# A two-layer transformer kernel: reordered row stage, biases moved to GpSimd, V copies moved to ScalarE

**Profile.** One profiled execution on the slowest core, in us unless ns is written; L12 is line 12 of the kernel. 1 busy time (PEld: TensorE's weight loads), 2 busy tenths in 40 slices (PEclk: granted clock), 3 DMA queues, 4 the chain that ended last, 5 costly groups with the idle time before them and its releaser, 6 DMA issues. The chain is left out here.

```text
span 2415.4 us, 43089 instructions; the slowest of 8 cores (2397.8 to 2415.4 us)
## 1 busy us (share of the span) xinstructions
PE 2077.0 (86%) x13024; PEld 812.4 (34%) x13024; DVE 1899.4 (79%) x2585; ACT 1549.8 (64%) x1948; POOL 371.5 (15%) x312
## 2 busy tenths in 40 slices
PE   3489999999998399989999999998874998989998
PEld 1243333333322134432333222222332444444444
DVE  4769999999999368756676999992565788888876
ACT  1239999999999234438888888888553333333332
POOL 1000000000000000002222333331321222222221
PEclk9899999999999799999999999999897999999999
DMA  9360222022100922213323563432774010001010
GB/s 181 112 131 1 44 44 44 2 43 43 35 1 1 122 70 82 76 51 79 83 75 93 124 140 114 114 106 54 234 222 110 18 36 28 26 36 36 20 35 27
DMA packets 119132, 174.66 MB, mean 72 GB/s; under 512 B 71392, under 2 KB 75488, under 8 KB 118768
## 3 DMA queue, kind: packets, MB, share of 16 engines
q1 hardware_dynamic: 79584, 148.84, 21.0%
q0 software_dynamic: 39328, 23.08, 7.0%
HBM read 136.11 MB, written 44.70 MB: 75 GB/s over the span
## 5 line engine op out<-in xcount | busy, mean ns | idle before, releaser
L588 DVE TENSOR_TENSOR a_msk<-a_psS,a_emask 128x1024 f32<-128x1024 f32 x512 | 588.9, 1216 | 33.4 <-ACT a_ebf L675 18.2
L675 ACT ACTIVATE a_ebf<-a_msk 128x1024 bf16<-128x1024 f32 x512 | 523.4, 1050 | 30.7 <-DVE a_msk L588 12.7
L680 ACT ACTIVATE a_ebf<-a_psS 128x1024 bf16<-128x1024 f32 x512 | 503.0, 1027 | 47.5 <-PE a_psS L751 38.3
L750 PE MATMUL a_psS<-a_qb,a_kb 64*128 64x512 bf16 x1024 | 393.9, 385 | 70.4 <-ACT a_ebf L680 41.6
L761 PE MATMUL a_pA<-a_ebf,c_v_all 128*64 128x512 bf16 x1024 | 397.6, 388 | 17.1 <-ACT a_ebf L675 16.6
L762 PE MATMUL a_pA<-a_ebf,c_v_all 128*64 128x512 bf16 x1024 | 399.1, 390 | 0.0
L751 PE MATMUL a_psS<-a_qb,a_kb 64*128 64x512 bf16 x1024 | 397.3, 388 | 0.0
L767 PE MATMUL a_pB<-a_ebf,c_ones 128*64 128x512 bf16 x1024 | 391.7, 383 | 0.0
L766 PE MATMUL a_pB<-a_ebf,c_ones 128*64 128x512 bf16 x1024 | 389.9, 381 | 0.9 <-ACT a_lsum L664 0.4
L720 PE MATMUL a_pj<-c_u_fm,c_wqk 128*64 128x512 bf16 x960 | 333.2, 395 | 15.9 <-ACT a_kb L627 4.5
L722 PE MATMUL a_pj<-c_u_fm,c_wqk 128*64 128x512 bf16 x960 | 334.9, 396 | 0.0
(11 more groups left out here) (164 smaller groups left out, 3225.5 us busy)
## 6 DMA issues: line engine op xcount, KB each, us to landing
xs<-r_xt SPq DMA_DIRECT2D x32, 512.0 KB, 3.0
a_emask<-a_gtab SPq DMA_DIRECT2D x16, 992.0 KB, 10.4
p_wch<-f_wd SPq DMA_DIRECT2D x32, 352.0 KB, 4.1
p_wch<-f_wg SPq DMA_DIRECT2D x22, 512.0 KB, 5.0
p_wch<-f_wu SPq DMA_DIRECT2D x22, 512.0 KB, 4.6
r_xt<-x SPq DMA_DIRECT2D x16, 512.0 KB, 4.2
r_xt<-xs SPq DMA_DIRECT2D x16, 512.0 KB, 4.3
f_xt<-xs SPq DMA_DIRECT2D x16, 512.0 KB, 3.6
```

The lines of the kernel that those rows point to most:

```text
L588: v.tensor_tensor(m3, p3, e3, ALU.mult).then_inc(mk, 1)
L675: s.activation(out=ebf[g % NE][:], in_=msk[g % NM][:], func=AF.Exp).then_inc(ex, 1)
L680: s.activation(out=ebf[g % NE][:], in_=psS[g % 2][:], func=AF.Exp, scale=np.float32(0.125)).then_inc(ex, 1)
L750: pe.matmul(psS[g % 2][:, 0:512], k[0:64, ksl], q[0:64, qsl], start=True, stop=True, tile_position=(0, 0))
```

**Starting point.**

| what | before |
|---|---|
| measured time, median of 3 | 2413.43 us (2411.59 to 2418.66) |
| profiled execution's own time | 2417.27 us |
| its span, slowest core | 2415.4 us (fastest core 2397.8) |
| busy: PE / DVE / ACT / POOL | 2077.0 / 1899.4 / 1549.8 / 371.5 us |
| first V matmul; first Q/K matmul of layer 0 | 33.12 us; 154.67 us |
| `rows0`: first load issued; first Q/K matmul of layer 1 | 796.97 us; 1066.26 us |

**Task.**

```
x = x + attention0(layernorm(x))   # scores times a decay mask per head, 16 heads of 64
x = x + ffn0(layernorm(x))         # one 1024x1024 linear with bias; input and weight
                                   # rounded to FP6 in blocks of 32
x = x + attention1(layernorm(x))   # plain softmax attention, then a layer norm of
                                   # (input + output) with gamma and beta
x = x + ffn1(layernorm(x))         # gate, up, down (2816 wide); inputs and weights FP4
```

**Modification.** Opening of layer 0: V is copied from PSUM by ScalarE without its bias, VectorE adds the table halves one tile later and takes four preparation steps per tile instead of six, and TensorE transposes three tiles ahead of the V projection. GpSimd waits for two normalised tiles before it loads Q/K weights, and prepares the FFN weight before the second pair's weights. V's bias is added to the weighted mean, by GpSimd in layer 0 and by VectorE in layer 1. `rows0`: FFN weight loaded during the last head pair, both biases added to x by GpSimd, five x buffers, V copied by ScalarE, next tile's output sum and norm ahead of a tile's FFN sum, and the block scale of the FP6 rounding in two operations with tensors of constants.

```diff
@@ heads, GpSimd
+        def bias(b):
+            ...
+            g.wait_ge(at, b + 1)
+            g.tensor_scalar(attn[:, (b // 4) * T + (b % 4) * 512:(b // 4) * T + (b % 4 + 1) * 512], mean[:],
+                            bv[:, b // 4:b // 4 + 1], None, ALU.add).then_inc(biased, 1)
...
+            if hp == 0 and layer == 0:
+                g.wait_ge(u_s, 2)
+            if hp == 1 and layer == 0:
+                prep.sync_units(g, 0, len(prep.units))
+            if layer == 0:
+                for b in range(max(4 * hp - 12, 0), max(4 * hp - 8, 0)):
+                    bias(b)
             if hp == 2 and layer == 0:
-                prep.sync_units(g, 0, len(prep.units))
@@ heads, SyncE
+            prep.sync_end(sp)
+            sp.wait_ge(mk, 64 * (NHP - 1))
+            for c in range(NC):
+                sp.dma_start(out=cm.wf[:, c * D:(c + 1) * D], in_=prep.units[0][1].ap()[:, c * 128:(c + 1) * 128],
+                             transpose=True).then_inc(cm.wf_in, 16)
@@ heads, VectorE
-                if t >= 2:
-                    v_copy(t - 2)
...
-                if 7 <= t < 11:
-                    table(t - 7)
-                if t >= 3:
-                    advance(units, 6)
-            v_copy(NT - 2)
-            v_copy(NT - 1)
+                if 8 <= t < 12:
+                    table(t - 8)
+                if t >= 4:
+                    advance(units, 4)
...
         def weigh(b):
             v.wait_ge(rc, b + 1)
-            v.tensor_mul(attn[:, (b // 4) * T + (b % 4) * 512:(b // 4) * T + (b % 4 + 1) * 512],
-                         pA[b % 2][:], rec[:]).then_inc(at, 1)
+            if b:
+                v.wait_ge(biased, b)
+            v.tensor_mul(mean[:], pA[b % 2][:], rec[:]).then_inc(at, 1)
+            if layer == 1:
+                v.wait_ge(at, b + 1)
+                v.tensor_scalar(attn[:, (b // 4) * T + (b % 4) * 512:(b // 4) * T + (b % 4 + 1) * 512], mean[:],
+                                bv[:, b // 4:b // 4 + 1], None, ALU.add).then_inc(biased, 1)
@@ heads, ScalarE
+        def v_copy(t):
+            s.wait_ge(vp, t + 1)
+            s.activation(out=v_all[:, t * D:(t + 1) * D], in_=psS[t % 2][:], func=AF.Identity,
+                         bias=np.float32(0.0)).then_inc(ve, 1)
@@ heads, TensorE
-            transposes(0)
-            for t in range(NT):
-                if t + 1 < NT:
-                    transposes(t + 1)
-                v_project(t)
+            for t in range(NT + 3):
+                if t < NT:
+                    transposes(t)
+                if t >= 3:
+                    v_project(t - 3)
@@ rows0, GpSimd
+        def out_bias(t):
+            g.wait_ge(x_in[t % NX], 16 * (t // NX + 1))
+            g.tensor_tensor(xt[t % NX][:], xt[t % NX][:], bob[:], ALU.add).then_inc(xo, 1)
+
+        def ffn_bias(t):
+            g.wait_ge(ua, t + 1)
+            g.tensor_tensor(xt[t % NX][:], xt[t % NX][:], fbb[:], ALU.add).then_inc(xf, 1)
@@ rows0, VectorE
+        out_add(0)
+        for t in range(NT + 1):
             if t < NT:
                 quant(t)
...
+            if t + 1 < NT:
+                out_add(t + 1)
+            if t:
+                ffn_add(t - 1)
@@ rows0, ScalarE
+        u(0)
+        for t in range(NT + 3):
+            if 3 <= t:
+                k = t - 3
+                s.wait_ge(vm, k + 1)
+                s.activation(out=v_all[:, k * D:(k + 1) * D], in_=pv[:], func=AF.Copy).then_inc(vc, 1)
...
+            if t + 1 < NT:
+                u(t + 1)
@@ rows0, TensorE
             for g in range(NHP):
-                pe.matmul(po[:, fsl], attn[:, g * T + t * 128:g * T + (t + 1) * 128],
-                          wo[:, g * D + fs * 512:g * D + (fs + 1) * 512], start=(g == 0), stop=False)
-            inst = pe.matmul(po[:, fsl], ones[0:1, :], cm.bo[0][0:1, fsl], start=False, stop=True)
+                inst = pe.matmul(po[:, fsl], attn[:, g * T + t * 128:g * T + (t + 1) * 128],
+                                 wo[:, g * D + fs * 512:g * D + (fs + 1) * 512], start=(g == 0), stop=(g == NHP - 1))
...
-                    inst = pe.matmul(pf[:, fsl], ones[0:1, :], fbr[0:1, fsl], start=False, stop=True)
```

More of the change, by code:

```diff
@@ L69, in __init__ @@
         self.lst = sp("lst", [128, NT * 16], F32)
-        self.bo = [sp(f"bo{i}", [1, D], BF16) for i in range(2)]
+        self.bo = sp("bo", [1, D], BF16)
         sp.at = SB_LOW + 8192
@@ L76, in __init__ @@
         self.rest = sp.at
+        self.wf = Space(nc, "c_", self.rest)("wf", [128, NC * D], BF16)
+        self.wf_in = nc.alloc_semaphore("first_ffn_weight_in")
+        self.bo_in = nc.alloc_semaphore("bo_row_in")
         self.wo_at = SB_END - NC * D * 2
@@ L82, in __init__ @@
         self.bn = Tally(nc, "half_statistics")
-        self.x_in = [nc.alloc_semaphore(f"x_in{i}") for i in range(4)]
-        self.x_st = [nc.alloc_semaphore(f"x_stored{i}") for i in range(4)]
+        self.x_in = [nc.alloc_semaphore(f"x_in{i}") for i in range(5)]
+        self.x_st = [nc.alloc_semaphore(f"x_stored{i}") for i in range(5)]
         self.wdT = [Space(nc, "c_", DN_AT)("wd0", [128, ND * D], BF16),
@@ L380, in heads @@
     attn, u_fm, v_all, wqk, eye, ones, epsb = cm.attn, cm.u_fm, cm.v_all, cm.wqk, cm.eye, cm.ones, cm.epsb
-    bq, bk = sb("bq", [128, NC], F32), sb("bk", [128, NC], F32)
+    if layer == 0:
+        emask = [sb(f"emask{i}", [128, 2 * 4096], F16) for i in range(2)]
+    bq, bk, bv = [sb(n, [128, NC], F32) for n in ("bq", "bk", "bv")]
     qkb = [[sb(f"{n}b{i}", [128, T], BF16) for i in range(2)] for n in "qk"]
@@ L385, in heads @@
         assert sb.at + 2 * 512 * 4 <= DN2_AT
-    lsum, rec = sb("lsum", [128, 512], F32), sb("rec", [128, 512], F32)
+    lsum, rec, mean = [sb(n, [128, 512], F32) for n in ("lsum", "rec", "mean")]
     if layer == 0:
@@ L389, in heads @@
         msk = [sb(f"msk{i}", [128, 1024], F32) for i in range(NM)]
-        emask = [sb(f"emask{i}", [128, 2 * 4096], F16) for i in range(2)]
         dm = sb("dm", [16, 8], F32)
@@ L427, in gpsimd_heads @@
     def gpsimd_heads(g):
+        def bias(b):
+            if b == 0:
+                g.wait_ge(c_in, 48)
+            g.wait_ge(at, b + 1)
+            g.tensor_scalar(attn[:, (b // 4) * T + (b % 4) * 512:(b // 4) * T + (b % 4 + 1) * 512], mean[:],
+                            bv[:, b // 4:b // 4 + 1], None, ALU.add).then_inc(biased, 1)
         if layer == 0:
@@ L447, in gpsimd_heads @@
                             [:, :, hp * 128:(hp + 1) * 128]).then_inc(w_in[hp % 2], 16)
+        if layer == 0:
+            for b in range(20, 32):
+                bias(b)
         if layer == 1:
@@ L478, in sync_heads @@
         sp.dma_start(out=bk[:], in_=dram["bk_pc"].ap()).then_inc(c_in, 16)
+        sp.dma_start(out=bv[:], in_=dram["bv_pc"].ap()).then_inc(c_in, 16)
         if layer == 0:
@@ L591, in vector_heads @@
         else:
-            v.wait_ge(c_in, 32)
+            v.wait_ge(c_in, 48)
             for i in range(8):
@@ L642, in scalar_heads @@
             rstd(0)
-            for t in range(NT):
+            for t in range(NT + 4):
                 if t + 1 < NT:
                     rstd(t + 1)
-                u_copy(t)
+                if t < NT:
+                    u_copy(t)
+                if t >= 4:
+                    v_copy(t - 4)
                 if t == 4:
@@ L656, in scalar_heads @@
                     table(t - 7)
-        s.wait_ge(c_in, 32)
+        s.wait_ge(c_in, 48)
         if layer == 0:
@@ L799, in rows0 @@
     attn, u_fm, v_all, eye, ones, wo = cm.attn, cm.u_fm, cm.v_all, cm.eye, cm.ones, cm.wo[0]
-    wf, wv = sb("wf", [128, NC * D], BF16), sb("wv", [128, NC * D], BF16)
-    bvb = sb("bvb", [128, D], F32)
-    fbr = sb("fbr", [1, D], BF16)
+    NX = 5
+    sb.at += 2 * NC * D
+    wf, wv = cm.wf, sb("wv", [128, NC * D], BF16)
+    bob, fbb = sb("bob", [128, D], F32), sb("fbb", [128, D], F32)
+    qmul, qeps = sb("qmul", [128, 32], F32), sb("qeps", [128, 32], F32)
     lsta = sb("lsta", [128, 2 * 16], F32)
     lstb = cm.lst
-    xt = [sb(f"xt{i}", [128, D], F32) for i in range(4)]
+    xt = [sb(f"xt{i}", [128, D], F32) for i in range(NX)]
     u32 = sb("u32", [128, D], F32)
@@ L812, in rows0 @@
     pxq, pu = ps("pxq", [128, 1024], BF16), ps("pu", [128, 1024], BF16)
-    wf_in, wv_in, row_in, bv_in = sem("wf_in"), sem("wv_in"), sem("rows_in"), sem("bv_in")
+    wv_in, bo_in, fb_in, q_set = sem("wv_in"), sem("bo_in"), sem("fb_in"), sem("quant_consts_set")
+    xo, xf = sem("x_out_bias"), sem("x_ffn_bias")
     x_in, st = cm.x_in, cm.x_st
@@ L824, in load @@
         def load(t):
[L825 to L834, removed]
+            if t >= NX:
+                sp.wait_ge(st[t % NX], 16 * (t // NX))
+            sp.dma_start(out=xt[t % NX][:], in_=x_d.ap()[t * 128:(t + 1) * 128, :]).then_inc(x_in[t % NX], 16)
+        load(0)
+        sp.dma_start(out=bob[:], in_=dA["bo_row"].ap().broadcast_to([128, D])).then_inc(bo_in, 16)
+        load(1)
```

(82 more changed lines are left out.)

21 lines of the change are left out of this document (6 added, 15 removed).

**Forecast.** The prediction took VectorE to set the pace in layer 0's opening and TensorE to bind the steady row stage. Gains of 28 + 20 + 20 = 68 us, less 5 us, gave 2413 - 63 = 2350 us, range 2330 to 2378 us.

**After the run.** The kernel now needs 1.7% less time.

| | before | after |
|---|---|---|
| measured time, median of 4 | 2414.16 us | 2374.98 us |
| ratio after/before | | 0.983 (95% interval 0.9807 to 0.9853) |
| profiled execution's own time | 2417.27 us | 2370.86 us |
| span of the slowest core | 2415.4 us | 2369.3 us |
| busy PE / DVE / ACT / POOL, us | 2077.0 / 1899.4 / 1549.8 / 371.5 | 2045.5 / 1915.2 / 1580.2 / 502.0 |

The change made the kernel about 41 us faster (0.017 x 2414 us), a gain of 1.5 to 1.9% by the interval: clear of noise, but under 2%. Some executions were disturbed, with one die or both at a lower clock; the ratio leaves them out, medians over all executions do not.

What follows compares the result with a forecast made beforehand.

Steps and rivals of the forecast that it cites:

- the case to which the forecast gave 0.03: Whole kernel: measured time the same as before, chance 0.03, beside 0.95 for faster and 0.02 for slower.
- Opening: Layer 0's opening: V copies go to ScalarE, tables come one turn later; 28 us won of 32.4 us copies and waits.
- Start of the row stage: Row stage's start: TensorE's waits of 17.1 us for a bias row and 10.5 us for FFN weights vanish; 20 us won.
- Steady row stage: Row stage's sixteen tiles: TensorE binds, four bias matmuls cost 1.7 us per tile, 27 us in all; 20 us won.
- Less 5 us for GpSimd's extra work: Taken off the sum: 5 us for GpSimd's extra work beside VectorE and for the second pair's later weights.
- The one rival named in the forecast: Layer 0's masks and row stage: GpSimd's additions and head biases slow VectorE, giving back 50 to 70 us, about 2415 us.

**Why the prediction was right in direction and range, and where its sum was off.**

The forecast was 2350 us (2330 to 2378), from three gains of 28, 20 and 20 us less 5 us for side effects. The kernel took 0.983 of before, about 2374 us: within the range, near its upper end. The direction was right. But the gain of 1.7% is less than the 2.6% forecast, and where a difference under 2% is called "the same" it is the case to which the forecast gave 0.03, not 0.95.

The two profiled executions differ by 46.1 us. The larger part is the opening of layer 0, 28.3 us: VectorE no longer waits in the same turn for ScalarE's decay tables (with the table sums put back in the same turn the opening alone grew by 23.4 us) and no longer copies V (with the copies back it grew by 8.3 us, by the median of the cores 5.7). The other is 22.5 us in the row stage (16.6 by the medians), mostly at its start and end. Some 6 us went back in the heads of layer 0. The gain would have been over 20 us larger, had GpSimd's bias additions not held VectorE up: without them the row stage took 24.3 us less.

The forecast added up three gains, 68 us, and took off 5 us. Without GpSimd's additions the gains were 28.3 us in the opening and 46.7 us in the row stage (by the medians 28.4 and 41.4), so this part was right in size. What was taken off should have been 24.3 us in the row stage and 5.8 us in the heads. That the range still held is luck in part: it reached only 3 us beyond the measured time, and the opening's 28 us came from two effects of another size than counted.

- **Opening, forecast 28 us: measured 28.3 us.** The size was right, its division was not. The forecast added the table waits (14.1 us) and the busy time of the copies (18.3 us). In the changed order the shift of the tables alone is worth 23.4 us, because the wait that it removes is longer there, 22.6 us: it stalls VectorE behind a chain through TensorE and ScalarE that starts with VectorE's own tile, and ScalarE's V copy (1.02 us) now lies in that chain. The copies are worth less than their busy time. One further reason gave nothing: V's weights landed sooner (a DMA of 28.7 us against 31.3, both issued at 1.57 us), but the first V matmul began at 34.02 us after 33.12, since TensorE now transposes three tiles ahead and waited 9.00 us for the fourth normalised tile.

- **Start of the row stage, forecast 20 us: measured 12.4 us (8.0 by the medians).** TensorE's waits of 17.1 us for the bias row and 10.5 us for the FFN weights did vanish, but VectorE's first sum waited 10.6 us for GpSimd, which first issued its weight loads, then waited for the broadcast row, then added for 2.3 us. Without the additions the stretch from first load to first store took 34.4 us in place of 42.9 (55.3 before): 20.9 us less than before, the forecast's 20.

- **Steady row stage (distance between the stores of two tiles), forecast 20 us over sixteen tiles: measured 2.6 us over twelve intervals and 7.4 us in the tail, 10.0 us in all.** The reading that TensorE binds and that four bias matmuls cost 1.7 us per tile was right: with the biases back on TensorE in the new order the period was 13.68 us, with no bias anywhere 12.12 us. What the forecast missed is that the binding engine changes: the period fell only from 13.74 to 13.52 us, with VectorE busy 91%. TensorE's granted clock, 0.97 there after 1.00, is not the reason: on a core where it was 1.00 (core 2, fourth to thirteenth store) the intervals were 13.4 to 13.8 us too. Of the 2.6 us, 1.5 lie in the first three intervals; the last nine were 13.47 us each before and 13.35 after. VectorE's quantise operation (rounding to FP6) grew from 1226 to 2067 ns, its write-back from 1225 to 1698 ns, a 128x32 scale from 181 to 939 + 318 ns, in all 2.4 us per tile. Without the additions they were 1225, 1225 and 192 + 192 ns. VectorE's lost copy and the new order gained nothing by themselves while TensorE bound: with the biases on TensorE the pace was that of before.

- **"Less 5 us for GpSimd's extra work": 24.3 us in the row stage. This is the term that failed.** It was too small by a factor of five, and it is the main error of the sum: the row stage took 246.8 us with GpSimd's additions and 222.6 us without them. Most of it is a conflict and not late data, as the kernel shows in which GpSimd made 32 additions on a buffer of its own that nobody reads: 13.54 us per tile and 2373.8 us in all, as in the changed kernel, and a row stage of 244.1 us. Late data shows only at the stage's start, where this kernel reached its first store after 38.8 us in place of 42.9. The price of one addition could be read before: the second row stage of the kernel before has 16 GpSimd additions of the same shape, 2348 ns each. The one rival named in the forecast, VectorE slowed where it binds, thus came true in the row stage, but not in layer 0's masks, where it was priced at 0.1 us each: with GpSimd adding V's bias beside them, the masks took 1216 ns on average, as before. They have one input in PSUM.

- **The tail of the row stage, from the thirteenth store to layer 1's first Q/K matmul, gave 7.4 us (6.4 by the medians).** It was as short with the biases back on TensorE (41.65 us, against 41.73 changed and 49.16 before), so it comes from the new order or from V's copies on ScalarE. No run separates the two.

- **The heads of layer 0 grew by 5.8 us (5.5 by the medians).** About 3.3 us lie at their end: the last weighted mean was followed by the next stage's first load after 1.0 us before (795.98 to 796.97), and after 4.3 us now (770.14 to 774.46), with GpSimd's last bias of 1.56 us in between. The rest, 2.5 us, was not traced to a cause; VectorE has stops of 1.12 and 0.56 us in the masks' first 25 us. The forecast put such costs and GpSimd's together at 5 us.

Of the mechanism, the Trainium skill says in "SBUF — State Buffer", section "Who interferes with whom", that GpSimd and VectorE share one pair of ports; a VectorE operation with both inputs in SBUF contends with a GpSimd operation that reads SBUF, whoever comes first holds the pair for its whole instruction, and with one of the inputs in PSUM there is no conflict. The traces agree. Quantise and write-back (two SBUF inputs) were held; the sum from PSUM (1219 ns) and the block maximum (1220 ns) were not, also in the tiles where they lay beside an addition. And the blocking went both ways: a GpSimd addition of 2.35 us took 3.40 us where VectorE had come first. The same section says that `tensor_scalar` can use both ports in a fast mode and then contends; the scale in one such operation took 950 ns beside GpSimd, 181 before.

No kernel with a third placement was run, such as additions timed beside VectorE's operations from PSUM. But the changed kernel holds one such tile by chance: an addition began just after the write-back had, lay beside the sum from PSUM, and the interval between two stores was 11.95 us, what the kernel without any addition takes (11.94).

**What to carry to other kernels.**

Before work moves to GpSimd from an engine that binds, look at what VectorE does at those moments: count its operations with two inputs in on-chip SBUF, and price each GpSimd operation at up to its full length on VectorE wherever they can meet. Here 4.7 us of additions per tile cost VectorE 2.4 us and used up its slack. Freeing one engine pays only down to the pace of the next, so the sum has to be made again for the engine that binds afterwards, with its slower operations. A wait inside one turn on a helper that depends on the same turn's own output costs about its idle time (22.0 us of idle time removed, 23.4 us won), but that time is not fixed: the same wait was 14.1 us in the kernel before and 22.6 us in the new order. One turn's delay brought it to 0.6 us.

**What the runs showed of the hardware that was not expected.**

- A 128x1024 float32 addition on GpSimd took 2.35 us where VectorE did not hold it; beside it a VectorE operation on 128x32 elements took 0.93 us in place of 0.19 and ended 0.06 us after it.
- A VectorE operation with one input tensor and two constants, 128x32 float32, is held by GpSimd too (950 ns on average, 181 before the change), while the reciprocal of the same size was not (353 ns in both kernels). The reciprocal came right after operations that had waited for the addition's end, so it says little about whether it would be held.
- With the scale in one operation in place of two the held time moved and hardly fell: scale, quantise and write-back together took 4935 against 5022 ns, and the period fell by 0.36 us.
- GpSimd's bias on a 128x512 tile took 1.56 us; the same operation on VectorE in layer 1 took 0.53 us.
